# Cross attention with three score banks and one projection bank in place of two and two

## The chip, the cores and the metric

The kernel is one launch on one core of a Trainium2 chip. The metric is the device time of that launch in microseconds (us). TensorE (PE, with its weight loads as PEld), VectorE (DVE), ScalarE (ACT) and GpSimdE (POOL) run own instruction streams in order, and wait for each other with counting semaphores; SyncE (SP) issues most of the DMAs.

## The reference

One decoder layer on x of 8 x 256 tokens and width 256: a Mamba block, a cross attention to a context, and a block of self attention and a mixture of four experts, each added to x. The change lies in the cross attention alone:

```
qh, kh, vh = proj_heads(q, Wq), proj_heads(k, Wk), proj_heads(v, Wv)     # 16 heads of 64
scores = einsum('bhqd,bhkd->bhqk', qh, kh) + attn_mask                    # 256 x 256 a head
probs  = softmax(scores, axis=-1)
ctx    = einsum('bhqk,bhkd->bhqd', probs, vh)
out    = einsum('bse,de->bsd', ctx, Wo)
```

q is the layer norm of x, k and v are the context.

## The kernel before

Tokens are worked through in NG = 4 groups of 512 (two batch rows). Each group passes `stage_mamba`, `stage_cross`, `stage_attention`; the experts follow once for all. So `stage_cross` runs four times, and each run is a block of its own at whose start and end the engines meet.

Products that need accuracy are split: every operand is a high part (rounded, type fp32r) and a low part (the rest), and `split_matmul` (L96) issues three matmuls, on L99, L100 and L101. A projection is two such splits, six matmuls of 512 columns. Its result lies in one of the eight PSUM banks of 512 numbers a partition; ACT copies the high part out, and DVE then subtracts it from the bank to get the low part. Only then is the bank free.

The 16 heads are taken in ET = 8 pairs j. For a pair, `project(j, 0)` makes q and `project(j, 1)` makes k. `place` (L999) is ACT's copy of the high part: for q two instructions of 64 rows (L1006), for k one (L1012). `place_low` (L1100) is DVE's low part: for q two instructions into ql, for k one into kl, all on L207. SP then moves the parts by DMA (L848, L853, L857) to where both heads of the pair can use them.

There are NHD = 32 turns n, one for a head and a batch row. PE's loop is on L969: in turn n it issues

- `scores(n + 3)` (L897, matmuls on L908 and L910), into one of the S2 banks,
- `turn(n)`, four transposes of the normalised probabilities (L922), into a T2 bank,
- in even turns `values(n // 2 - 1)` (L934), the product with v for the two heads of turns n - 2 and n - 1,
- in every second turn a projection of a later pair (`next_projection`, L820), and from turn 24 on parts of the output projection (`project_out`, L938).

DVE's loop (L1124): `masked(n)` adds the mask and takes the row extreme (L1079), then `invert(n - 1)` (L1085), then `place_low` of a projection, `place` of odd turns' transposed probabilities from T2 to pt (L1091), and `low` of the heads (L207). ACT's loop (L1042): two exponentials (L1046), `place` of a projection, `place_probs` of even turns (L1027), `high` of the heads (L1020); in the first group also a few rounded weights (L1060). POOL normalises (L864). Both copies into pt wait until `values` of the turns before has read pt: `place_probs(n)` and DVE's `place(n)` wait for `values_ready` to reach n // 2.

Before, PJ is two banks, `ps[0]` for q and `ps[3]` for k: `project(j, which)` waits for the low part of the same kind of pair j - 1, and projections come in odd turns. S2 is `ps[1]` and `ps[2]`.

Of the kernel before, what the change touches and what calls it, by code (L numbers as in the profile page):

```python
# [20 lines left out]
QT = S // P  # L21
# [747 lines left out]
def stage_cross(nc, ctx, g, W, RAWS, K, XN, XG, CX, KL, ps, s, w, last):  # L769
    with ExitStack() as own:  # L770
# [20 lines left out]
        pt = sb("pt", [P, 2, 2 * S])  # L791
        first_heads = sb("first_heads", [P, 2, ET // 2, GN], FR)

        PJ, S2, T2, O2 = (ps[0], ps[3]), ps[1:3], ps[4:6], ps[6:8]
        ident = K["const"][:, C_ID:C_ID + P]
        NU = ET * 2
        NHD = 2 * NU
        NV = GT * 2


        RB = [bank[:, i * D:(i + 1) * D] for bank in PJ for i in range(QT)]
        SIZE = {n: W[n][0].shape[1] * W[n][0].shape[2] for n in LATE}
        SPLIT = pieces([n for n in LATE if n not in IN_MAMBA], SIZE) if g == 0 else []
        block = own.enter_context(nc.Block())
# [8 lines left out]

        def bank_of(j, which):

            return (*O2, *T2)[2 * j + which] if j < 2 else PJ[which]

        def projected(j, which):

# [1 line left out]

        def next_projection(n):

            if n % 4 == 1 and n // 4 + 2 < ET:
                return n // 4 + 2, 0
            if n % 4 == 3 and n // 4 + 3 < ET:
                return n // 4 + 3, 1
            return None

# [48 lines left out]
        def _(pe):  # L878
            def project_v(n):

                bank = ps[n % 4]
                pe.wait_ge(s["v_placed_by_scalar"], n - 3)
                project_values(pe, bank, n, c, W).then_inc(s["v_projected"], 1)

            def project(j, which):

                if j == 2:
                    pe.wait_ge(*((s["v_placed_by_scalar"], NV - 2) if which == 0 else (s["v_placed_by_vector"], 2)))
                elif j > 2:
                    pe.wait_ge(s[("q_low", "k_low")[which]], j)  # L890
                w, x = (W["wq"], (uh, ul)) if which == 0 else (W["wk"], c)
                for k in range(KD):
                    ins = split_matmul(pe, bank_of(j, which)[:], [a[:, k, j * P:(j + 1) * P] for a in w],
                                       [a[:, k, :] for a in x], k == 0, k == KD - 1)
                ins.then_inc(s["qk_projected"], 1)

            def scores(n):  # L897
                u, hp = n // 2, n % 2
                j, b = u // 2, u % 2
                if b == 0 and hp == 0:  # L900
                    pe.wait_ge(MQ[j % 2], 32 * (j // 2 + 1))
                    pe.wait_ge(MK[j % 2], 64 * (j // 2 + 1))
                    pe.wait_ge(ML[j % 2], 64 * (j // 2 + 1))
                if n >= 2:
                    pe.wait_ge(s["scores_masked"], 2 * (n - 1))
                for qt in range(QT):
                    out = S2[n % 2][:, qt * S:(qt + 1) * S]
                    pe.matmul(out, qst[:, j % 2, hp, tokens(b, qt)], klst[j % 2][:, hp, b * S:(b + 1) * S],  # L908
                              start=True, stop=False)
                    ins = pe.matmul(out, qst[:, j % 2, hp, tokens(b, qt)], kst[:, j % 2, hp, b * S:(b + 1) * S],  # L910
                                    start=False, stop=True)
                ins.then_inc(s["scores_ready"], 1)
# [25 lines left out]
            def project_out(b, k):  # L938

                pe.wait_ge(s["heads_low"], 2 * k + b + 1)  # L940
                if k == 0:
                    pe.wait_ge(s[("q_low", "k_low")[b]], ET)
                    if g == 0 and b == 0:
                        pe.wait_ge(w["cross_low"], 2)
                for i, t in enumerate(range(b * QT, (b + 1) * QT)):
                    ins = split_matmul(pe, RB[t], [heads(part, k)[:, t * P:(t + 1) * P] for part in range(2)],
                                       [w[:, k, :] for w in W["wo"]], k == i == 0, k == ET - 1 and i == QT - 1)
                if k == ET - 1:
                    ins.then_inc(s["out_projected"], 1)
# [19 lines left out]
            for n in range(NHD + 1):  # L969
                if n + AHEAD < NHD:  # L970
                    scores(n + AHEAD)
                if n < NHD:
                    turn(n)
                if n == NHD:
                    project_out(1, 4)
                    project_out(1, 5)
                if n >= 2 and n % 2 == 0:
                    values(n // 2 - 1)
                if next_projection(n):
                    project(*next_projection(n))  # L980
                if 24 <= n < 31:
                    project_out(0, n - 24)
                if NHD - 2 <= n < NHD:
                    project_out(1, 2 * (n - NHD + 2))
                    project_out(1, 2 * (n - NHD + 2) + 1)
# [4 lines left out]
        @block.scalar  # L990
        def _(act):
            def place_v(n):
                t, half, bank = n // 2, n % 2, ps[n % 4]
                if n >= 4:
                    act.wait_ge(s["v_projected"], n - 3)
                act.activation(va[:, t, half * 8:half * 8 + 8, :], bank[:].rearrange("p (h d) -> p h d", h=8),
                               ACT.Copy).then_inc(s["v_placed_by_scalar"], 1)
# [24 lines left out]
            def place_probs(n):  # L1022

                act.wait_ge(s["probs_turned"], n + 1)
                if n >= 2:
                    act.wait_ge(s["values_ready"], n // 2)
                act.activation(pt[:, 0, :], T2[0][:], ACT.Copy).then_inc(s["probs_placed_by_scalar"], 1)  # L1027
# [11 lines left out]
            place_v(6)  # L1039
            place(1, 0)  # L1040
            place(1, 1)
            for n in range(2 * NU + 4):  # L1042
                if n < NHD:
                    for qt in range(QT):
                        act.wait_ge(s["scores_masked"], 2 * n + qt + 1)
                        act.activation(pp[:, n % PB, qt, :], pp[:, n % PB, qt, :], ACT.Exp, bias=nm[:, n % PB, qt:qt + 1],  # L1046
                                       scale=-1.0, accum_out=sums[:, n % PB, qt:qt + 1]).then_inc(s["probs_exp"], 1)
                if n == 1:
                    place(2, 1)
                elif n >= AHEAD and next_projection(n - AHEAD):  # L1050
                    place(*next_projection(n - AHEAD))
                if n >= AHEAD and n - AHEAD < NHD and (n - AHEAD) % 2 == 0:
                    place_probs(n - AHEAD)
                if n >= 5 and n % 2 == 1:
                    high((n - 5) // 2)
                if n % 4 == 3 and n // 4 < len(SPLIT):
                    i = n // 4
                    name, k = SPLIT[i]
                    act.wait_ge(w[f"{name}_in"], 16)
                    act.activation(piece_of(W[name][0], name, k, SIZE[name]), piece_of(RAWS[name], name, k, SIZE[name]),  # L1060
                                   ACT.Copy).then_inc(w["cross_high"], 1)

        @block.vector
        def _(dve):
            ch = Chain(dve, s["chain"])

            def place_v(n):
                t, half, bank = n // 2, n % 2, ps[n % 4]
                dve.wait_ge(s["v_projected"], n - 3)
                dve.tensor_copy(va[:, t, half * 8:half * 8 + 8, :],  # L1070
                                bank[:].rearrange("p (h d) -> p h d", h=8)).then_inc(s["v_placed_by_vector"], 1)

            def masked(n):
                b = n // 2 % 2
                dve.wait_ge(s["scores_ready"], n + 1)
                if n >= PB:
                    dve.wait_ge(s["probs_turned"], n - PB + 1)
                for qt in range(QT):
                    dve.tensor_tensor_reduce(out=pp[:, n % PB, qt, :], in0=S2[n % 2][:, qt * S:(qt + 1) * S],  # L1079
                                             in1=mask[:, b * QT + qt, :], scale=-1.0, scalar=3e38, op0=ALU.add,  # L1080
                                             op1=ALU.min, accum_out=nm[:, n % PB, qt:qt + 1]).then_inc(s["scores_masked"], 1)

# [38 lines left out]
            place_v(7)  # L1121
            place_low(1, 0)
            place_low(1, 1)
            for n in range(2 * NU + 5):  # L1124
                if n < NHD:
                    masked(n)
                if 1 <= n <= NHD:
                    invert(n - 1)
                if n == 3:
                    place_low(2, 1)  # L1130
                elif n >= AHEAD + 1 and next_projection(n - AHEAD - 1):
                    place_low(*next_projection(n - AHEAD - 1))
                if n >= AHEAD and n - AHEAD < NHD and (n - AHEAD) % 2:
                    place(n - AHEAD)
                if n >= 6 and n % 2 == 0:
                    low((n - 6) // 2)
# [1054 lines left out]
```

## Time and profile before

| what | value |
|---|---|
| time, median of 3 runs | 1342.0 us (1341.4 to 1343.88) |
| the profiled execution | 1341.4 us, its span 1339.6 us |
| PE busy | 1189.9 us, 89% of the span |
| DVE, ACT, POOL busy | 893.1, 688.7, 439.6 us (67%, 51%, 33%) |
| largest groups of `stage_cross` | POOL L864 133.0 us, ACT L1046 127.9, DVE L1079 97.8, PE L922 78.2, PE L908 73.9, PE L934 69.4 |
| chain that ended last | PE bank on L99, L100, L101 5% each |

A share of busy time says which engine is scarce on the whole; what a change of order is worth is read where that engine waits or does not. In a row of the trace the first number is the start in us from the start of the span, the second how long it took; `[1.07 <-PE bank L101]` at its end is idle time of that engine ahead of it, and who ended it. Matmuls are pipelined: the step from one start to the next is the time that PE gives to one, and their own durations overlap.

### The profile page before, as it was taken

Reading aid. Unit: us, or ns where it says so; the run is one execution under the profiler, and the core shown is the slowest. Engines: PE = TensorE matmul, PEld = TensorE weight load, DVE = VectorE, ACT = ScalarE, POOL = GpSimd, SP = SyncE. Lnnn points to the kernel's source line nnn. Section 1 sums busy time; section 2 is a strip of 40 time slices with the busy share of each in tenths; the row PEclk is TensorE's granted clock in tenths of the full one; section 3 lists DMA queues with packets and bytes.
Section 4 is the critical chain, followed back from the end, with each engine's and each line's share of the span. In section 5 each row is a group of like instructions: output and inputs, shape, how many; then the busy total and the mean of one; then the engine's idle time right before and its main releaser. Section 6 shows DMA issues by size and latency. Waiting matters only on the chain. (4 is left out here: it accounts for less than half of the span.)

```text
span 1339.6 us, 24169 instructions
## 1 busy us (share of the span) xinstructions
PE 1189.9 (89%) x7674; PEld 1005.6 (75%) x7674; DVE 893.1 (67%) x2863; ACT 688.7 (51%) x1759; POOL 439.6 (33%) x469
## 2 busy tenths in 40 slices
PE   5888988989899899889989989898995589999997
PEld 4676778957677797677778867677894568888886
DVE  6766757767575677666767766585687875555553
ACT  4638816653585475537717663684575123323322
POOL 2306515140243431314415140242430283333332
PEclk9988999989999999999999989899997599999999
DMA  6016500010561001026400010651701012222221
GB/s 259 1 41 150 126 17 1 1 63 1 120 153 43 17 2 64 1 59 149 109 17 1 1 63 1 144 139 49 284 2 35 12 21 40 33 40 41 33 40 24
DMA packets 45657, 80.30 MB, mean 60 GB/s; under 512 B 8448, under 2 KB 18176, under 8 KB 45024
## 3 DMA queue, kind: packets, MB, share of 16 engines
q1 hardware_dynamic: 37376, 69.19, 19.1%
q0 software_dynamic: 6720, 9.18, 4.3%
q8 instruction: 66, 1.08, 0.4%
q10 hardware_dynamic: 1440, 0.39, 0.2%
q14 instruction: 55, 0.45, 0.1%
HBM read 28.01 MB, written 8.78 MB: 27 GB/s over the span
## 5 line engine op out<-in xcount | busy, mean ns | idle before, releaser
L864 POOL TENSOR_TENSOR b_pp<-b_pp,b_rc 128x512 f32<-128x512 f32 x128 | 133.0, 1042 | 249.6 <-DVE b_rc L1085 249.5
L1046 ACT ACTIVATE b_pp<-b_pp,b_nm 128x256 f32<-128x256 f32 x256 | 127.9, 501 | 38.2 <-DVE b_nm L1079 37.3
L1079 DVE CUSTOM_DVE_ANT_0 b_pp<-bank,mask 128x256 f32<-128x256 f32 x256 | 97.8, 421 | 60.5 <-PE bank L910 59.7
L1367 PE MATMUL bank<-c_v,c_pt 128*128 128x68 f32 x768 | 102.1, 269 | 4.4 <-DVE c_pt L1603 4.0
L1791 POOL DMA_INDIRECT out<-e_ys,e_ids x35 | 56.4, 1612 | 144.9 <-DVE e_ys L2034 144.7
L1367 PEld LDWEIGHTS bank<-c_v,c_pt 128*128 128x128 f32 x768 | 97.3, 191 | 8.1 <-DVE c_pt L1603 7.2
L1905 ACT ACTIVATE e_th<-bank 128x512 f32<-128x512 f32 x35 | 21.0, 601 | 153.7 <-PE bank L101 153.7
L99 PE MATMUL bank<-e_up_low,e_xh 128*128 x210 | 90.1, 429 | 7.6 <-DVE e_xl L207 6.0
L1270 POOL TENSOR_SCALAR c_qv<-c_rot,const 128x512 fp32r<-128x512 f32 x48 | 74.3, 1568 | 64.4 <-ACT c_rot L1483 64.4
L1345 PE MATMUL bank<-c_kv,c_qv 128*128 128x128 f32 (+1 forms) x512 | 89.1, 298 | 0.0
L1595 DVE CUSTOM_DVE_ANT_0 c_pp<-bank,const 128x128 f32<-128x128 f32 (+1 forms) x256 | 79.9, 349 | 11.2 <-PE bank L1345 10.8
L908 PE MATMUL bank<-k_low_twice,b_qst 128*128 128x256 f32 x256 | 73.9, 312 | 15.0 <-DMA b_qst<-b_ql 13.4
L101 PE MATMUL bank<-e_up_high,e_xh 128*128 x210 | 84.3, 401 | 0.0
L100 PE MATMUL bank<-e_up_high,e_xl 128*128 x210 | 83.8, 399 | 0.0
L922 PE MATMUL bank<-const,b_pp 128*128 128x128 f32 x512 | 78.2, 276 | 2.7 <-POOL b_pp L864 2.7
L196 PE MATMUL bank<-identr 128*128 128x512 f32 x184 | 54.2, 445 | 28.9 <-PEq L770 16.1
L2017 DVE SCALAR_TENSOR_TENSOR e_th<-e_th,bank 128x512 f32<-128x512 f32 x70 | 38.7, 554 | 59.5 <-ACT e_th L1905 52.4
L908 PEld LDWEIGHTS bank<-k_low_twice,b_qst 128*128 128x128 f32 x256 | 49.6, 194 | 37.1 <-DMA b_qst<-b_ql 16.0
L1507 ACT ACTIVATE c_pp<-c_pp,c_nm 128x128 f32<-128x128 f32 x128 | 51.4, 402 | 48.9 <-DVE c_nm L1595 48.3
L934 PE MATMUL bank<-b_pt,b_va 128*64 128x256 f32 x512 | 69.4, 392 | 1.5 <-issue 1.5
L1355 PE MATMUL bank<-const,c_pp 128*128 128x128 f32 x384 | 63.3, 274 | 5.4 <-ACT c_pp L1510 5.4
L196 PEld LDWEIGHTS bank<-identr 128*128 128x128 f32 x184 | 38.2, 216 | 39.0 <-issue 16.8
(410 smaller groups left out, 3646.0 us busy)
## 6 DMA issues: line engine op xcount, KB each, us to landing
b_kst<-b_kh SPq DMA_DIRECT2D x128, 128.0 KB, 2.3
k_low_twice<-b_kl SPq DMA_DIRECT2D x128, 128.0 KB, 2.4
b_qst<-b_ql SPq DMA_DIRECT2D x64, 128.0 KB, 2.3
raw_up<-in_w SPq DMA_DIRECT2D x4, 768.0 KB, 10.1
raw_down<-in_w SPq DMA_DIRECT2D x4, 768.0 KB, 11.8
XN<-in_x SPq DMA_DIRECT2D x5, 512.0 KB, 3.3
context<-in_ctxT SPq DMA_DIRECT2D x4, 512.0 KB, 5.9
mask<-in_mask SPq DMA_DIRECT2D x4, 512.0 KB, 6.3
```

Source lines behind the costliest of these rows:

```text
L99: pe.matmul(out, ah, bl, start=start, stop=False)
L100: pe.matmul(out, al, bh, start=False, stop=False)
L101: return pe.matmul(out, ah, bh, start=False, stop=stop)
L196: pe.matmul(bank[:].rearrange("p (a b) -> p a b", b=P), K["identr"][:], K["identr"][:].unsqueeze(1).to_broadcast([P, GN // P, P]), start=T ...
L864: pool.tensor_tensor(pp[:, n % PB], pp[:, n % PB], rc[:, n % PB].unsqueeze(2).to_broadcast([P, QT, S]), ALU.mult).then_inc(s["probs_normal ...
L908: pe.matmul(out, qst[:, j % 2, hp, tokens(b, qt)], klst[j % 2][:, hp, b * S:(b + 1) * S], start=True, stop=False)
L922: ins = pe.transpose(T2[n % 2][:, kt * S + qt * P:kt * S + (qt + 1) * P], pp[:, n % PB, qt, kt * P:(kt + 1) * P], ident)
L1046: act.activation(pp[:, n % PB, qt, :], pp[:, n % PB, qt, :], ACT.Exp, bias=nm[:, n % PB, qt:qt + 1], scale=-1.0, accum_out=sums[:, n % PB, ...
L1079: dve.tensor_tensor_reduce(out=pp[:, n % PB, qt, :], in0=S2[n % 2][:, qt * S:(qt + 1) * S], in1=mask[:, b * QT + qt, :], scale=-1.0, scala ...
L1345: ins = pe.matmul(SB[n % 3][:, qt * P:qt * P + w], qv[:, m % 2, r, at:at + P], kv[:, m % 2, part, b * S:b * S + w], start=part == 0, stop= ...
L1367: ins = pe.matmul(OB[u % 2][:, at:at + AKV * AVW], pt[:, n % 4, i * P:(i + 1) * P], v[:, b * QT + kt].rearrange("p a b -> p (a b)"), start ...
L1595: dve.tensor_tensor_reduce(out=pp[:, n % 4, w], in0=SB[n % 3][:, w], in1=causal[:, (QT - 1 - qt) * P:QT * P], scale=-AD ** -0.5, scalar=3e ...
```

## The change

Projections now share one bank, PJ = `ps[0]`, and scores have three, S3 = `ps[1]` to `ps[3]`. With that:

- q of a pair is projected in turns 0, 4, 8, ... 20 and k in turns 2, 6, ... 18, each one turn earlier than before, ahead of `values` and not behind it. Each waits for the low part of the projection that had the bank last: q of pair j for `k_low` j + 1, k of pair j for `q_low` j.
- `scores(n)` waits for `masked(n - 3)` where it waited for `masked(n - 2)`.
- ACT's `place_probs` stands at the head of its turn, ahead of the exponentials and the copy of the projection. Of a projection, the copy by ACT and the low part by DVE come in the same relation to the turn as before, so one turn earlier.
- The low part of k of pair 2 is taken by DVE in turn 2 (was 3), parts of the output projection start in turn 23 (was 24), and the residual is read from `ps[0]` and `ps[3]` as before.

```diff
-        PJ, S2, T2, O2 = (ps[0], ps[3]), ps[1:3], ps[4:6], ps[6:8]
+        PJ, S3, T2, O2 = ps[0], ps[1:4], ps[4:6], ps[6:8]
...
-            if n % 4 == 1 and n // 4 + 2 < ET:
+            if n % 4 == 0 and n // 4 + 2 < ET:
                 return n // 4 + 2, 0
-            if n % 4 == 3 and n // 4 + 3 < ET:
+            if n % 4 == 2 and n // 4 + 3 < ET:
                 return n // 4 + 3, 1
...
-                if j == 2:
-                    pe.wait_ge(*((s["v_placed_by_scalar"], NV - 2) if which == 0 else (s["v_placed_by_vector"], 2)))
-                elif j > 2:
-                    pe.wait_ge(s[("q_low", "k_low")[which]], j)
+                if j >= 2:
+                    if which == 0:
+                        pe.wait_ge(s["k_low"], j + 1)
+                    elif j >= 3:
+                        pe.wait_ge(s["q_low"], j)
...
-                if n >= 2:
-                    pe.wait_ge(s["scores_masked"], 2 * (n - 1))
+                if n >= 3:
+                    pe.wait_ge(s["scores_masked"], 2 * (n - 2))
...
                 if n < NHD:
                     turn(n)
+                if next_projection(n):
+                    project(*next_projection(n))
                 if n == NHD:
                     project_out(1, 4)
                     project_out(1, 5)
                 if n >= 2 and n % 2 == 0:
                     values(n // 2 - 1)
-                if next_projection(n):
-                    project(*next_projection(n))
-                if 24 <= n < 31:
-                    project_out(0, n - 24)
+                if 23 <= n < 30:
+                    project_out(0, n - 23)
...
-            for n in range(2 * NU + 4):
+            for n in range(NHD + AHEAD + 1):
+                if n >= AHEAD and n - AHEAD < NHD and (n - AHEAD) % 2 == 0:
+                    place_probs(n - AHEAD)
                 if n < NHD:
...
                 elif n >= AHEAD and next_projection(n - AHEAD):
                     place(*next_projection(n - AHEAD))
-                if n >= AHEAD and n - AHEAD < NHD and (n - AHEAD) % 2 == 0:
-                    place_probs(n - AHEAD)
...
-                if n == 3:
+                if n == 2:
                     place_low(2, 1)
```

PE around a projection of q (pair 3), before; L922 is `turn`, L99 to L101 the projection, L908 and L910 `scores`, L934 `values`:

```order
L922 MATMUL bank<-const,b_pp 128x128 [waits b_probs_placed_by_vector,b_probs_normalised]
L922 MATMUL bank<-const,b_pp 128x128 x3
L99 MATMUL bank<-ul,wq_high 128x512 [waits b_q_low]
L100 MATMUL bank<-uh,wq_low 128x512
L101 MATMUL bank<-uh,wq_high 128x512
L99 MATMUL bank<-ul,wq_high 128x512
L100 MATMUL bank<-uh,wq_low 128x512
L101 MATMUL bank<-uh,wq_high 128x512
L908 MATMUL bank<-k_low_twice_60,b_qst 128x256 [waits b_scores_masked]
L910 MATMUL bank<-b_kst,b_qst 128x256
L908 MATMUL bank<-k_low_twice_60,b_qst 128x256
```

and after the change (two lines were added above, so L923, L935, L909, L911 are the same lines):

```order
L923 MATMUL bank<-const,b_pp 128x128 [waits b_probs_placed_by_scalar,b_probs_normalised]
L923 MATMUL bank<-const,b_pp 128x128 x3
L99 MATMUL bank<-ul,wq_high 128x512 [waits b_k_low]
L100 MATMUL bank<-uh,wq_low 128x512
L101 MATMUL bank<-uh,wq_high 128x512
L99 MATMUL bank<-ul,wq_high 128x512
L100 MATMUL bank<-uh,wq_low 128x512
L101 MATMUL bank<-uh,wq_high 128x512
L935 MATMUL bank<-b_pt,b_va 64x256 [waits b_probs_placed_by_vector,b_probs_placed_by_scalar]
L935 MATMUL bank<-b_pt,b_va 64x256 x3
L909 MATMUL bank<-k_low_twice_60,b_qst 128x256 [waits b_k_low_moved_even,b_scores_masked,b_k_moved_even,b_q_moved_even]
```

The projection has moved from behind an odd turn, where `scores` follow it, to behind an even one, where `values` follow it, and it waits for the k ahead of it in place of the q.

ACT around the same copy of q (L1006, now L1010), before; L1046 (L1052) are the exponentials, L1012 (L1016) the copy of k, L1027 (L1031) `place_probs`, L1020 (L1024) the heads, L1060 a weight:

```order
L1046 ACTIVATE b_pp,b_sums<-b_pp,b_nm 128x256 [waits b_scores_masked] x2
L1027 ACTIVATE b_pt<-bank 128x512 [waits b_values_ready,b_probs_turned]
L1020 ACTIVATE b_first_heads<-bank 128x256 [waits b_values_ready]
L1060 ACTIVATE wo_high<-raw_wo 128x1024 [waits w_wo_in]
L1046 ACTIVATE b_pp,b_sums<-b_pp,b_nm 128x256 [waits b_scores_masked] x2
L1006 ACTIVATE b_qst<-bank 64x512 [waits b_scores_ready,b_qk_projected]
L1006 ACTIVATE b_qst<-bank 64x512
L1046 ACTIVATE b_pp,b_sums<-b_pp,b_nm 128x256 [waits b_scores_masked] x2
```

and after:

```order
L1052 ACTIVATE b_pp,b_sums<-b_pp,b_nm 128x256 [waits b_scores_masked] x2
L1031 ACTIVATE b_pt<-bank 128x512 [waits b_values_ready,b_probs_turned]
L1052 ACTIVATE b_pp,b_sums<-b_pp,b_nm 128x256 [waits b_scores_masked] x2
L1010 ACTIVATE b_qst<-bank 64x512 [waits b_scores_ready,b_qk_projected]
L1010 ACTIVATE b_qst<-bank 64x512
L1062 ACTIVATE wo_high<-raw_wo 128x1024 [waits w_wo_in]
L1024 ACTIVATE b_first_heads<-bank 128x256 [waits b_values_ready]
L1052 ACTIVATE b_pp,b_sums<-b_pp,b_nm 128x256 [waits b_scores_masked] x2
L1031 ACTIVATE b_pt<-bank 128x512 [waits b_values_ready,b_probs_turned]
```

`place_probs`, which waits for `values_ready`, stood behind the copies of q and k and now stands ahead of them and of two exponentials.

## Rows read from the trace of the kernel before

**Rows 1.** Windows: after a wait, around another, the body of a cross stage.

```profile
core 0: us, PE busy (x) PEld busy (x) DVE busy (x) ACT busy (x) POOL busy (x), PEclk, DMA share, GB/s
107.30:112.60 5.30, 5.27 (x18) 4.69 (x19) 1.55 (x6) 1.91 (x6) 3.07 (x2) 0.50 0.78 181
326.00:334.00 8.00, 6.62 (x41) 5.70 (x40) 7.18 (x31) 0.00 (x0) 0.06 (x1) 1.00 0.00 0
114.20:159.38 45.18, 45.18 (x311) 35.58 (x309) 36.69 (x138) 40.72 (x122) 26.89 (x25) 1.00 0.59 138
```

**Rows 2.** Waits of PE over the span: total, times, longest, in us.

```profile
PE bank L908 <- DMA b_qst<-b_ql: 13.4, 6, 3.2
PE bank L99 <- DVE a_yl L207: 4.1, 3, 1.4
```

**Rows 3.** Timeline of PE, one period of four turns.

```profile
118.64 0.39 PE L908 MATMUL bank<-k_low_twice,b_qst 128*128 128x256 f32 x1
...
119.57 0.48 PE L99 MATMUL bank<-ul,wq_high 128*128 128x512 f32 x1
...
122.04 1.08 PE L934 MATMUL bank<-b_pt,b_va 128*64 128x256 f32 x8
123.06 0.38 PE L908 MATMUL bank<-k_low_twice,b_qst 128*128 128x256 f32 x1
...
123.63 0.60 PE L922 MATMUL bank<-const,b_pp 128*128 128x128 f32 x4
123.99 0.48 PE L99 MATMUL bank<-context_low,wk_high 128*128 128x512 f32 x1
...
125.46 0.28 PE L908 MATMUL bank<-k_low_twice,b_qst 128*128 128x256 f32 x1
...
128.41 0.48 PE L99 MATMUL bank<-ul,wq_high 128*128 128x512 f32 x1
```

**Rows 4.** Timeline of PE where two turns follow without anything between.

```profile
159.02 0.60 PE L922 MATMUL bank<-const,b_pp 128*128 128x128 f32 x4
159.38 0.37 PE L908 MATMUL bank<-k_low_twice,b_qst 128*128 128x256 f32 x1
...
159.94 0.27 PE L922 MATMUL bank<-const,b_pp 128*128 128x128 f32 x1
```

**Rows 5.** Timeline of ACT and DVE in the same period.

```profile
118.81 0.60 ACT L1027 ACTIVATE b_pt<-bank 128x512 f32<-128x512 f32 x1
119.31 0.38 ACT L1020 ACTIVATE b_first_heads<-bank 128x256 fp32r<-128x256 f32 x1
...
120.52 0.51 ACT L1046 ACTIVATE b_pp<-b_pp,b_nm 128x256 f32<-128x256 f32 x1
...
121.50 1.19 ACT L1006 ACTIVATE b_qst<-bank 64x512 fp32r<-64x512 f32 x2
...
122.72 1.39 DVE L207 SCALAR_TENSOR_TENSOR b_ql<-bank,b_qst 64x512 fp32r<-64x512 f32 x2 [0.15 <-ACT b_qst L1006]
...
125.66 0.60 ACT L1012 ACTIVATE b_kh<-bank 128x512 fp32r<-128x512 f32 x1
...
126.14 0.42 DVE L1079 CUSTOM_DVE_ANT_0 b_pp<-bank,mask 128x256 f32<-128x256 f32 x1 [0.22 <-PE bank L910]
...
126.91 0.67 DVE L207 SCALAR_TENSOR_TENSOR b_kl<-bank,b_kh 128x512 fp32r<-128x512 f32 x1
...
129.03 0.67 DVE L1091 COPY b_pt<-bank 128x512 f32<-128x512 f32 x1
```

**Rows 6.** Timeline, first turns of the stage.

```profile
103.49 0.66 PE L922 MATMUL bank<-const,b_pp 128*128 128x128 f32 x4 [0.67 <-POOL b_pp L864]
...
106.16 0.69 DVE L207 SCALAR_TENSOR_TENSOR b_kl<-bank,b_kh 128x512 fp32r<-128x512 f32 x1 [0.83 <-DMA k_low_twice<-b_kl]
...
107.33 0.58 PE L908 MATMUL bank<-k_low_twice,b_qst 128*128 128x256 f32 x1 [3.19 <-DMA b_qst<-b_ql]
```

**Rows 7.** Timeline of PE, turn 25.

```profile
163.27 0.38 PE L908 MATMUL bank<-k_low_twice,b_qst 128*128 128x256 f32 x1 [0.38 <-DMA b_qst<-b_ql]
```

More of the change, by code:

```diff
@@ L798, in stage_cross @@
         NV = GT * 2
-        RB = [bank[:, i * D:(i + 1) * D] for bank in PJ for i in range(QT)]
+        RB = [bank[:, i * D:(i + 1) * D] for bank in (PJ, S3[2]) for i in range(QT)]
         SIZE = {n: W[n][0].shape[1] * W[n][0].shape[2] for n in LATE}
@@ L814, in bank_of @@
         def bank_of(j, which):
-            return (*O2, *T2)[2 * j + which] if j < 2 else PJ[which]
+            return (*O2, *T2)[2 * j + which] if j < 2 else PJ
         def projected(j, which):
@@ L879, in project_v @@
             def project_v(n):
-                bank = ps[n % 4]
+                bank = (PJ, *S3)[n % 4]
                 pe.wait_ge(s["v_placed_by_scalar"], n - 3)
@@ L903, in scores @@
                     pe.wait_ge(ML[j % 2], 64 * (j // 2 + 1))
-                if n >= 2:
-                    pe.wait_ge(s["scores_masked"], 2 * (n - 1))
+                if n >= 3:
+                    pe.wait_ge(s["scores_masked"], 2 * (n - 2))
                 for qt in range(QT):
-                    out = S2[n % 2][:, qt * S:(qt + 1) * S]
+                    out = S3[n % 3][:, qt * S:(qt + 1) * S]
                     pe.matmul(out, qst[:, j % 2, hp, tokens(b, qt)], klst[j % 2][:, hp, b * S:(b + 1) * S],
@@ L941, in project_out @@
                 if k == 0:
-                    pe.wait_ge(s[("q_low", "k_low")[b]], ET)
-                    if g == 0 and b == 0:
-                        pe.wait_ge(w["cross_low"], 2)
+                    if b:
+                        pe.wait_ge(s["scores_masked"], 2 * (NHD - 2))
+                    else:
+                        pe.wait_ge(s["q_low"], ET)
+                        if g == 0:
+                            pe.wait_ge(w["cross_low"], 2)
                 for i, t in enumerate(range(b * QT, (b + 1) * QT)):
@@ L992, in place_v @@
             def place_v(n):
-                t, half, bank = n // 2, n % 2, ps[n % 4]
+                t, half, bank = n // 2, n % 2, (PJ, *S3)[n % 4]
                 if n >= 4:
@@ L1051, in _ @@
                     place(*next_projection(n - AHEAD))
-                if n >= AHEAD and n - AHEAD < NHD and (n - AHEAD) % 2 == 0:
-                    place_probs(n - AHEAD)
-                if n >= 5 and n % 2 == 1:
-                    high((n - 5) // 2)
                 if n % 4 == 3 and n // 4 < len(SPLIT):
@@ L1061, in _ @@
                                    ACT.Copy).then_inc(w["cross_high"], 1)
+                if n >= 5 and n % 2:
+                    high((n - 5) // 2)
         @block.vector
@@ L1067, in place_v @@
             def place_v(n):
-                t, half, bank = n // 2, n % 2, ps[n % 4]
+                t, half, bank = n // 2, n % 2, (PJ, *S3)[n % 4]
                 dve.wait_ge(s["v_projected"], n - 3)
@@ L1078, in masked @@
                 for qt in range(QT):
-                    dve.tensor_tensor_reduce(out=pp[:, n % PB, qt, :], in0=S2[n % 2][:, qt * S:(qt + 1) * S],
+                    dve.tensor_tensor_reduce(out=pp[:, n % PB, qt, :], in0=S3[n % 3][:, qt * S:(qt + 1) * S],
                                              in1=mask[:, b * QT + qt, :], scale=-1.0, scalar=3e38, op0=ALU.add,
@@ L1123, in _ @@
             place_low(1, 1)
-            for n in range(2 * NU + 5):
+            for n in range(NHD + AHEAD + 2):
                 if n < NHD:
@@ L1128, in _ @@
                     invert(n - 1)
-                if n == 3:
+                if n == 2:
                     place_low(2, 1)
-                elif n >= AHEAD + 1 and next_projection(n - AHEAD - 1):
+                elif n > AHEAD and next_projection(n - AHEAD - 1):
                     place_low(*next_projection(n - AHEAD - 1))
```

## The prediction

> **What bounds the kernel now.** I read the windows of one stage first, then the list of waits of PE, then the timeline of PE and of ACT and DVE over four turns. In the body of a cross stage PE is busy for all of 45.18 us, at full clock [rows 1]. A period of four turns, from one projection of q (Q) to the next, takes PE 128.41 - 119.57 = 8.84 us [rows 3], and nothing in it is a wait. ACT, DVE and POOL are late nowhere there, so nothing done for them can shorten the period; a new wait of PE adds all of itself. What PE does lose in a cross stage is at its edges: 3.19 us for the DMA of q of pair 1 [rows 6], after which its matmuls run at half clock for 5.3 us, 0.50 in the granted clock (1.2 GHz, after 2.4) [rows 1], and 0.38 us for the DMA of q of pair 7 [rows 7]. The list of waits has the same two lines for all four stages together: 13.4 us in 6 waits [rows 2].
>
> **The start.** PE ends turn(0) at 103.49 + 0.66 = 104.15 and now wants Q of pair 2 before scores(4). That Q waits for k_low of pair 2. DVE begins it when the DMA of the k_low before has landed, 106.16, and ends at 106.85 [rows 6]; Q can start at 106.90, not in the middle of the idle time but 0.43 us before its end. Since the same work follows in another order, the gain is 0.43. It could be more only if k_low came earlier, and that is bound by the same DMAs on SP, whose number and order do not change. At most Q (1.4 us) would fit in the gap.
>
> **The body.** With one bank, every projection waits until the low part of the one before has left it. I lay the turns out from the end of Q (time 0, in turn 4m), with these steps from the trace. PE: values 1.02 (122.04 to 123.06), scores behind values 0.57, turn 0.36, a projection 1.47 (all [rows 3]), scores behind turn 0.56 [rows 4]. PE comes to the next k (K, turn 4m+2) at 1.02 + 0.57 + 0.36 + 0.56 + 0.36 = 2.87.
>
> What K waits for is q_low. Its chain begins at values, since ACT now has place_probs ahead of the rest, and place_probs(4m) waits for values_ready 2m, that is for the values which stand behind Q in the same turn. Steps: values done at 1.02; place_probs starts 0.17 later (118.64 to 118.81) and holds ACT for 0.50 (to 119.31); two exponentials 0.98 (120.52 to 121.50); the copy of q 1.19, and DVE starts 0.03 after it (121.50 to 122.72); q_low 1.39 [rows 5]; and PE's start 0.05 after that (an estimate, from the 0.03 between ACT's end and DVE's start). Sum 0.17 + 0.50 + 0.98 + 1.22 + 1.39 + 0.05 = 4.31, so K starts at 5.33. PE waits 5.33 - 2.87 = **2.46 us**.
>
> K to the next Q is the same with the copy of k, 0.60, and k_low 0.67 [rows 5]: 0.17 + 0.50 + 0.98 + 0.63 + 0.67 + 0.05 = 3.00 after values, so 4.02 against PE's 2.87: **1.15 us**. Nothing else on ACT is in the way in either case: the heads' copy and the first group's rounded weights stand behind the copy of the projection. Queued behind each wait of PE are the values of its turn, and behind these place_probs; the loop closes on itself, and the period becomes 8.84 + 2.46 + 1.15 = 12.45.
>
> How many: Q in turns 0, 4, ... 20, K in turns 2, 6, ... 18. So five waits for q_low and five for k_low in a stage. The first for q_low is shorter, as turn 0 has no values: DVE's masked(4) is the last link, behind scores(4): 0.57 + 0.20 + 0.77 (masked pair and invert, 126.14 to 126.91 [rows 5]) + 1.39 + 0.05 = 3.0, against 1.85 for PE; 1.1 at full clock and about 0.2 if PE is still at half. I take 0.65.
>
> Turn 22 has values but no K ahead of them. They need pt of turn 21, which DVE copies (0.67, as at 129.03 [rows 5]) behind q_low of pair 7: 5.28 + 0.67 + 0.05 = 6.00 against 2.87: **3.13 us**. The wait for the DMA of pair 7, 0.38 [rows 7], goes: q is projected a turn earlier and PE comes later. The third bank of scores buys nothing, as PE waits for masked only once a stage and then stands at turn(0) behind POOL anyhow [rows 6]. project_out a turn earlier is the same work; its heads are ready by several turns; it counts nothing, at worst a few tenths.
>
> **The clock.** After 3.19 us of waiting it fell to half; around a wait of 1.4 us [rows 2] it stayed at 1.00 [rows 1]. Five waits of a stage now lie between these, 2.46 to 3.13. If none of them brings the clock down the cost is nothing; if each costs what the one at the start does, half of 5.3 us, it is 13.2 us a stage. A part of the slow work lies in time in which PE would wait anyhow. I take three drops of 1.2 us, half of K and values: 3.6.
>
> **Sum.** A stage: -0.43 + 0.65 + 4 x 2.46 + 5 x 1.15 + 3.13 - 0.38 + 3.6 = 22.2 us. Four stages: 88.6. The profiled execution took 1341.4 us (1339.6 of span and 1.8 around it), 0.6 below the median of the runs: 1341.4 + 88.6 = 1430.0, against 1342.0.
>
> **Rivals.**
>
> A. *The chain is shorter.* If place_probs were no link, because its wait had been met by the time ACT comes to it, the chain to q_low would run over DVE alone, where q_low stands behind masked(4m+4): 1.02 + 0.57 + 0.20 + 0.77 + 1.39 + 0.05 = 4.00 against 2.87, 1.13 each; to k_low 3.28, 0.41 each; turn 22 1.8. A stage: -0.43 + 0.65 + 4 x 1.13 + 5 x 0.41 + 1.8 - 0.38 = 8.2, four 33: 1374. For it speaks only that I may have misplaced a wait; against it, values(2m-1) are issued behind Q, and ACT's stream has the wait in front of the copy.
>
> B. *The clock stays low.* If the repeated waits hold the clock at half from turn 2 to turn 20, PE's 8.84 become 17.68 a period, with the waits nearly swallowed (2.87 becomes 5.0 or so against 5.33). Five periods of 17.68 + 0.6 in place of 8.84 cost 47 us, with the edges 49 a stage: 1342 + 196, some 1538. Against it: PE would be busy nearly throughout, and after 107.3 it came back from half clock while just as busy [rows 1].
>
> The Trainium skill ("TensorE: Matmul & The Clock Gate", the section on a second failure mode, by cycling through PSUM banks) says that short idles between groups of matmuls can make the clock swing between its two levels. By that rule the clock term would be nearer to its upper end, 13.2 a stage, and the time about 1341.4 + 4 x (22.2 - 3.6 + 13.2) = 1469. The row with 1.4 us of waiting does not agree, the one with 3.19 does.
>
> C. *Faster.* If low parts came in time, because ACT and DVE have slack in sum (40.72 and 36.69 of 45.18 us busy [rows 1]), the body would keep its 8.84. Then what is left is the start: Q wholly in the shadow of the DMA, 1.4, 0.38 at turn 25, and, where PE's idle then is short enough to keep the clock, half of 5.3: 4.4 a stage, 1324. It decides from 0.17 + 0.50 + 0.98 + ... being no more than 1.85 where it is 4.31; both engines work in order, so their sum of slack does not help.
>
> D. *No change:* a body that waits about as much as the edges gain, 0.8 to 4.4 us a stage. Nothing speaks for it beyond an error in both directions.
>
> **How the numbers follow.** The forecast 0.73, with its own range 1395 to 1460; A 0.14; B, with the mean cases up to it, 0.05; C 0.05; D 0.03. The range from 1368 to 1462 leaves out C, D, and B, and a few per cent at each end of the forecast. Within 0.2% is about what a measurement of this kernel can tell from no change. Faster 0.05, same 0.03, slower 0.92.
>
> **What would show it.** In the profile after: PE's first matmul of K (L99 with wk_high) waits for DVE's b_ql 2.3 to 2.6 us, four times a stage; its first of Q waits for b_kl 1.0 to 1.3, five times; values of turn 22 wait about 3.1 for b_pt; the period is near 12.4; ACT's place_probs is what waits for values in every even turn. The wait for the DMA b_qst stays in turn 1 at about nothing, as k_low takes its place with 2.7 us. The clock shows 0.50 in some stretches of 3 to 5 us of the body. It is wrong if the period is near 8.84, if the chain to q_low starts at masked (A), or if PE's clock in the body is 0.50 throughout (B).

## The result: 1442.6 us, 7% slower

| | before | changed |
|---|---|---|
| median | 1342.94 us (4 runs, 1341.4 to 1344.95) | 1442.62 us (4 runs, 1437.43 to 1445.52) |
| ratio | | 1.0737, 95% interval 1.0697 to 1.0777 |
| span of the profiled execution | 1339.6 us | 1440.6 us |
| the four cross stages, first transpose to first residual | 96.8, 95.3, 95.9, 95.8 us | 119.2, 120.9, 118.9, 122.4 us |

The forecast was 1430.0, with its own range 1395 to 1460 inside a wider one of 1368 to 1462. Of the 101.0 us between the two spans 97.5 lie in the four cross stages. The other 3.5 lie outside them, where the change edits nothing: the profiled execution of before has 955.7 us there, changed 959.3, and the experiments below 957.7 to 962.9.

The windows of the first cross stage, of before and then of changed (the columns as in [rows 1]):

```profile
86.41:183.25 96.84, 91.83 (x604) 74.11 (x605) 60.54 (x220) 68.40 (x197) 41.00 (x37) 0.96 0.47 110
```

```profile
85.34:204.50 119.16, 97.89 (x604) 75.18 (x605) 62.19 (x220) 67.35 (x197) 41.16 (x37) 0.94 0.38 89
```

PE does the same 604 instructions. Its idle time goes from 5.0 to 21.3 us, and its busy time grows by 6.1, some of it the slower matmuls at half clock, some the ends of matmuls ahead of a wait, which the trace counts as busy (an idle time shown as 2.22 us is 2.46 by the starts, see below). The waits of PE in that stage, changed (us in total, times, longest); the counterpart over the span is [rows 2]:

```profile
PE bank L99 <- DVE b_ql L207: 9.5, 5, 2.2
PE bank L99 <- DVE b_kl L207: 7.3, 6, 2.7
...
PE bank L935 <- issue: 3.0, 1, 3.0
PE bank L923 <- POOL b_pp L864: 1.3, 1, 1.3
```

The line of the DMA of q, 13.4 us in [rows 2], is gone; two lines of low parts and one of values (released by "issue" here; the row of b_pt below shows by whom) have taken its place. PE's timeline, the start of the stage and the body, the counterpart of [rows 6] and [rows 3]:

```profile
105.81 0.50 PE L99 MATMUL bank<-ul,wq_high 128*128 128x512 f32 x1 [2.74 <-DVE b_kl L207]
...
110.26 0.60 PE L923 MATMUL bank<-const,b_pp 128*128 128x128 f32 x4
111.47 0.50 PE L99 MATMUL bank<-context_low,wk_high 128*128 128x512 f32 x1 [0.62 <-DVE b_ql L207]
...
115.58 0.60 PE L923 MATMUL bank<-const,b_pp 128*128 128x128 f32 x4
117.10 0.50 PE L99 MATMUL bank<-ul,wq_high 128*128 128x512 f32 x1 [0.92 <-DVE b_kl L207]
...
118.68 1.08 PE L935 MATMUL bank<-b_pt,b_va 128*64 128x256 f32 x8
119.69 0.38 PE L909 MATMUL bank<-k_low_twice,b_qst 128*128 128x256 f32 x1
...
121.18 0.60 PE L923 MATMUL bank<-const,b_pp 128*128 128x128 f32 x4
124.00 0.50 PE L99 MATMUL bank<-context_low,wk_high 128*128 128x512 f32 x1 [2.22 <-DVE b_ql L207]
...
129.62 0.50 PE L99 MATMUL bank<-ul,wq_high 128*128 128x512 f32 x1 [0.92 <-DVE b_kl L207]
...
174.44 0.60 PE L923 MATMUL bank<-const,b_pp 128*128 128x128 f32 x4
178.03 1.98 PE L935 MATMUL bank<-b_pt,b_va 128*64 128x256 f32 x8 [2.99 <-issue]
```

From one projection of q (Q) to the next it is 129.62 - 117.10 = 12.52 us where it was 8.84; the projection of k (K) lies between. And ACT and DVE in the same turns, the counterpart of [rows 5]:

```profile
119.87 0.60 ACT L1031 ACTIVATE b_pt<-bank 128x512 f32<-128x512 f32 x1 [2.29 <-PE bank L935]
120.36 0.50 ACT L1052 ACTIVATE b_pp<-b_pp,b_nm 128x256 f32<-128x256 f32 x1
...
121.35 1.18 ACT L1010 ACTIVATE b_qst<-bank 64x512 fp32r<-64x512 f32 x2
...
122.56 1.39 DVE L207 SCALAR_TENSOR_TENSOR b_ql<-bank,b_qst 64x512 fp32r<-64x512 f32 x2 [0.92 <-ACT b_qst L1010]
...
177.23 0.69 DVE L1095 COPY b_pt<-bank 128x512 f32<-128x512 f32 x1
```

Read it as one chain: PE is through with values at 119.69, place_probs starts at 119.87, the exponentials at 120.36, the copy of q at 121.35, q_low runs from 122.56 to 123.95, and K starts at 124.00. ACT waits 2.29 us for values at the head of the turn, with the copy of q queued behind. The last row is the copy of pt of turn 21, which ends at 177.9 and releases the values at 178.03.

### The profile page after: what moved, and what is told of

It reads as the page before. It is cut to its first block and busy times, and to the rows that moved or that the text cites. A ratio compares the mean times of both kernels' runs of the same rounds, so it can differ in the third digit from the quotient of the medians.

```text
span 1440.6 us, 24169 instructions
## 1 busy us (share of the span) xinstructions
PE 1225.9 (85%) x7674; PEld 1017.5 (71%) x7674; DVE 900.3 (62%) x2863; ACT 681.3 (47%) x1759; POOL 439.4 (30%) x469
## 5 line engine op out<-in xcount | busy, mean ns | idle before, releaser
L1083 DVE CUSTOM_DVE_ANT_0 b_pp<-bank,mask 128x256 f32<-128x256 f32 x256 | 97.5, 419 | 118.0 <-PE bank L911 117.9
L1052 ACT ACTIVATE b_pp<-b_pp,b_nm 128x256 f32<-128x256 f32 x256 | 127.0, 500 | 13.9 <-DVE b_nm L1083 13.5
L1031 ACT ACTIVATE b_pt<-bank 128x512 f32<-128x512 f32 x64 | 38.3, 598 | 156.7 <-PE bank L935 156.7
L99 PE MATMUL bank<-e_up_low,e_xh 128*128 x210 | 90.6, 432 | 7.7 <-DVE e_xl L207 6.2
L935 PE MATMUL bank<-b_pt,b_va 128*64 128x256 f32 x512 | 77.4, 427 | 12.3 <-issue 11.9
L101 PE MATMUL bank<-e_up_high,e_xh 128*128 x210 | 84.5, 402 | 0.0
L923 PE MATMUL bank<-const,b_pp 128*128 128x128 f32 x512 | 79.7, 280 | 5.4 <-POOL b_pp L864 5.4
L196 PE MATMUL bank<-identr 128*128 128x512 f32 x184 | 56.1, 457 | 28.9 <-PEq L770 16.1
L909 PE MATMUL bank<-k_low_twice,b_qst 128*128 128x256 f32 x256 | 78.4, 328 | 0.0
L911 PE MATMUL bank<-b_kst,b_qst 128*128 128x256 f32 x256 | 69.3, 292 | 0.0
```

The costliest lines, as they stand in the source:

```text
L99: pe.matmul(out, ah, bl, start=start, stop=False)
L101: return pe.matmul(out, ah, bh, start=False, stop=stop)
L923: ins = pe.transpose(T2[n % 2][:, kt * S + qt * P:kt * S + (qt + 1) * P], pp[:, n % PB, qt, kt * P:(kt + 1) * P], ident)
L935: ins = pe.matmul(O2[u % 2][rows, 0:S], va[:, b * QT + kt, 2 * j + hp, :], pt[:, hp, kt * S:(kt + 1) * S], start=kt == 0, stop=kt == QT - 1)
L1083: dve.tensor_tensor_reduce(out=pp[:, n % PB, qt, :], in0=S3[n % 3][:, qt * S:(qt + 1) * S], in1=mask[:, b * QT + qt, :], scale=-1.0, scala ...
```

## The experiments

The theory: three orders within a turn make the loss, not the shared bank alone. Q ahead of values puts values at the head of the chain; place_probs ahead of ACT's copy of the projection makes it a link; projections in even turns put DVE's low part ahead of the copy into pt that the same turn's values need. Its rivals: the shared bank costs by itself; the third score bank matters. Each ratio is against runs of the kernel before made beside that experiment (medians 1341.5 to 1343.1).

**e1: place_probs behind the copy again.**

```
ACT, turn n:
-   place_probs(n - 3)
    exponentials(n)
    place(projection)
+   place_probs(n - 3)
```

> The changed kernel with one thing undone: ACT's place_probs stands behind the exponentials and the copy of the projection again. Theory (the chain to q_low starts at the values behind Q, through place_probs): with place_probs out of the chain, q_low is 1.13 us late in place of 2.46 and k_low 0.41 in place of 1.15, turn 22 waits 1.8 in place of 3.1; 8.2 us a stage, some 1375 us, and the clock is nearly undisturbed. Rival (the shared bank costs what it costs, whatever ACT's order): no change, 1442 us. In the trace PE's wait for b_ql falls from 2.2 to about 0.9 us by the theory.

Measured 1381.81 us, 1.0287 (1.0253 to 1.0320). 61 us of the 100 are gone. In the body:

```profile
127.90 0.50 PE L99 MATMUL bank<-ul,wq_high 128*128 128x512 f32 x1 [0.19 <-DVE b_kl L207]
...
133.49 0.50 PE L99 MATMUL bank<-context_low,wk_high 128*128 128x512 f32 x1 [0.77 <-DVE b_ql L207]
...
138.37 0.50 PE L99 MATMUL bank<-ul,wq_high 128*128 128x512 f32 x1 [0.18 <-DVE b_kl L207]
```

The waits are those of the shorter chain (0.77 where 2.22 was, 0.19 where 0.92 was). So the link through place_probs is shown. The time is 7 us more than expected, but not in the cross stages: the four of them take 417.2 us against 383.9 before, 33.3 more where the theory has 33. The 7 us lie outside the stages (962.9 against 955.7 us), where the edit changes nothing.

**e2: values ahead of the projection again.**

```
PE, even turn:  scores, turn
-   project, values
+   values, project
```

> The changed kernel with PE's order in a turn undone: values ahead of the projection. Theory: the chain to q_low (4.3 us from values) then runs beside Q, scores, turn, scores, turn and the next values (5.3 us), so PE does not wait for q_low or k_low in the body at all. What is left is DVE's copy into pt, which stands behind q_low (1.7 us late for the values of turns 2, 6, ... 22) and k_low (0.9 late for turns 4, 8, ... 20): 6 x 1.66 + 5 x 0.92 - 0.8 = 13.8 us a stage, some 1397 us. Rival (with one bank each projection must wait for the last, wherever values stand): PE still waits for b_ql and b_kl, near 1442. A second rival: with no wait for low parts everything is as before, 1342.

Measured 1395.65 us, 1.0394 (1.0364 to 1.0425), within 2 us of the theory. No projection waits in the body (one does at the start, 2.7 us for k_low, as in changed); values do:

```profile
124.37 1.08 PE L935 MATMUL bank<-b_pt,b_va 128*64 128x256 f32 x8 [1.66 <-issue]
...
129.70 1.08 PE L935 MATMUL bank<-b_pt,b_va 128*64 128x256 f32 x8 [0.82 <-issue]
```

Expected were 1.66 and 0.92. That a shared bank must make the projections of the body wait is refuted; that all is then as before is refuted too.

**e4: the third score bank taken away.**

```
-        PJ, S3, T2, O2 = ps[0], ps[1:4], ...     scores(n) in S3[n % 3], waits for masked(n - 3)
+        PJ, S3, T2, O2 = ps[0], ps[1:3], ...     scores(n) in S3[n % 2], waits for masked(n - 2)
```

> The changed kernel with two score banks (ps[1], ps[2]) and the third left idle; all else as changed. Theory: the third bank buys nothing, since the score bank is free long before it is wanted; the same time as the changed kernel, 1442 us within 3. Rival: the third bank covers part of the waits, and without it they grow, 0.5 us a turn or 1500 us.

Measured 1444.05 us, 1.0729 (1.0675 to 1.0783), the same as changed. The bank that the change buys with the shared one is worth nothing in time.

**e8: the changed order with the old banks.**

```
-        PJ, S3 = ps[0], ps[1:4]
+        PJ, S3 = (ps[0], ps[3]), ps[1:3]        and each kind waits for its own low part, as before
```

> The changed kernel's order of turns on all engines, but with the banks of the kernel before: q in ps[0], k in ps[3], two score banks. This leaves the cost of the order alone. Theory: no wait for q_low or k_low by projections, but DVE's pt copy stands behind q_low and k_low in the same even turn: about 1.7 us before values in turns 2, 6, ... and 0.65 in the others, some 13 us a stage, 1395 us. Rival (the order costs nothing, the shared bank all): 1342 us. Rival (the bank costs nothing, the order all): 1442 us.

Measured 1383.43 us, 1.0306 (1.0272 to 1.0339). Values wait, projections don't:

```profile
122.20 1.08 PE L934 MATMUL bank<-b_pt,b_va 128*64 128x256 f32 x8 [1.57 <-issue]
...
126.87 1.08 PE L934 MATMUL bank<-b_pt,b_va 128*64 128x256 f32 x8 [0.18 <-issue]
```

The order with the old banks costs 41 us, where I had put it at 52. Two things make the difference. Of the lesser wait I expected 0.65 and it is 0.33 by the starts (Q starts at 125.07, the values at 126.87, and a projection takes 1.47), 0.18 as shown. And at the start of the stage, which I had not counted, q of pair 2 has a free bank, so its projection falls into the idle time:

```profile
PE bank L908 <- DMA b_qst<-b_ql: 1.8, 1, 1.8
```

That wait was 3.19 [rows 6]. Both one-sided rivals fall.

**e9: the changed kernel with projections in odd turns.**

```
-            if n % 4 == 0 and n // 4 + 2 < ET:        -            if n % 4 == 2 and n // 4 + 3 < ET:
+            if n % 4 == 1 and n // 4 + 2 < ET:        +            if n % 4 == 3 and n // 4 + 3 < ET:
```

> The changed kernel (one projection bank, three score banks, place_probs first, projections ahead of values in a turn) with one thing undone: projections come in odd turns, q in 1, 5, ... 21 and k in 3, 7, ... 19. Theory: between Q and the K after it PE has scores, turn, values, scores, turn (2.95 us) and q_low follows 3.1 us after Q (masked(n + 1) stands right behind Q, no values are in the chain), so PE waits 0.2 to 0.4 us for q_low and not at all for k_low; DVE's pt copy has the projection's 1.47 us more, so values do not wait. 0.2 to 0.5 us a period, 1 to 2.5 a stage: 1342 + 4 to 10, some 1348 us. That says the shared bank costs under 10 us and the even turns the rest. Rival (the shared bank costs what e8 against the changed kernel shows, 60 us): 1400 us.

Measured 1350.28 us, 1.0057 (1.0042 to 1.0072). PE's waits in the first stage:

```profile
PE bank L909 <- DMA b_qst<-b_ql: 3.2, 1, 3.2
PE bank L99 <- DVE b_ql L207: 2.1, 3, 0.9
PE bank L923 <- POOL b_pp L864: 1.4, 1, 1.4
```

The shared bank, with projections in odd turns, costs 7 us; 2.1 us of waits for q_low stand in this stage. (e9 still has place_probs first and three score banks.) So the bank without the even turns costs 7, the order without the shared bank 41, both 100. Neither is most of it: half the loss arises from the two together. In even turns the low part is the last thing done, and with one bank it is also the first thing wanted. e1 and e2 show what makes that wait long: with place_probs or values out of the chain 61 and 47 us of the loss are gone, though the bank stays shared and the turns even.

**e7: one bank, even turns, the best order that I saw for them.**

```
PE, even turn:   scores, turn, values, project
DVE, even turn:  masked, invert, place (copy into pt), place_low       (was: place_low, place)
```

> The changed kernel (one projection bank, three score banks) with two orders changed: values ahead of the projection on PE, and DVE's copy into pt ahead of the low part of a projection. Theory: the chain to q_low (values, place_probs, exponentials, copy, low part: 4.3 us) runs beside 5.3 us of PE work, and pt is copied 3.5 us after values where PE wants it after 3.3; so no wait above 0.3 us is left in the body and the period is 8.84 again. With the edges -0.4 to -0.8 us a stage: 1340 us, 1336 to 1346. That says the order costs everything and the shared bank nothing. Rival (the shared bank costs by itself): 1360 us or more, with PE waiting for b_ql or b_kl in the body.

Measured 1359.70 us, 1.0124 (1.0101 to 1.0146): the expectation of 1340 missed, and its rival named this time (1360 or more, with a wait for b_ql in the body). The body has a wait before each values and one before each K:

```profile
120.14 0.60 PE L923 MATMUL bank<-const,b_pp 128*128 128x128 f32 x4
120.97 1.08 PE L935 MATMUL bank<-b_pt,b_va 128*64 128x256 f32 x8 [0.23 <-issue]
122.22 0.50 PE L99 MATMUL bank<-context_low,wk_high 128*128 128x512 f32 x1 [0.17 <-DVE b_ql L207]
...
125.94 1.08 PE L935 MATMUL bank<-b_pt,b_va 128*64 128x256 f32 x8 [0.23 <-issue]
...
131.90 0.50 PE L99 MATMUL bank<-context_low,wk_high 128*128 128x512 f32 x1 [0.17 <-DVE b_ql L207]
```

131.90 - 122.22 = 9.68 us a period, 0.84 over 8.84. By the starts, values come 0.83 us after the turn ahead of them (120.14 to 120.97) where before has 0.52 (121.52 to 122.04, the row below), so each of the two loses 0.31; K comes 1.25 us after values (120.97 to 122.22) where values take 1.02, so it loses 0.23. Together that is the 0.84 but for rounding: 0.62 of it for the copy of pt, which is order, and 0.23 for q_low, which is the shared bank. The expectation had named waits of up to 0.3 us and put them at nothing; in 20 periods they are 17 us. The turn ahead of values in before, its values at 122.04 in [rows 3]:

```profile
121.52 0.60 PE L922 MATMUL bank<-const,b_pp 128*128 128x128 f32 x4
```

In e7 DVE copies pt right behind masked(n), and masked(n) stands behind the scores of the odd turn:

```profile
119.43 0.42 DVE L1083 CUSTOM_DVE_ANT_0 b_pp<-bank,mask 128x256 f32<-128x256 f32 x1 [1.63 <-PE bank L911]
...
120.20 0.67 DVE L1095 COPY b_pt<-bank 128x512 f32<-128x512 f32 x1
```

In before and in e9 a projection in that odd turn gives the copy the time, and the values of the body do not wait.

**e5: matmuls that fill the waits.** This version has two score banks, as e4, so that `ps[3]` is free for matmuls whose results nobody reads.

```
+                    keep_busy(pe, ps[3], K, (0 if n == 0 else 4) if n % 4 == 0 else (2 if n == 2 else 10))
                     project(*next_projection(n))
+                if n == 22:
+                    keep_busy(pe, ps[3], K, 13)
```

> The changed kernel with two score banks, and matmuls on the idle bank ps[3] (128x512, identity, results read by nobody) in front of the projections and of the values of turn 22: 10 ahead of k, 4 ahead of q, 2 ahead of the first k, 13 in turn 22, sized from 0.22 us each to fit within the waits of 2.46, 1.15 and 3.13 us. Work is added and no wait is shortened; what changes is that PE is not idle in the body. Theory: the waits as a chain cost 18.6 us a stage whatever the clock, and what the changed kernel takes above that (1442 - 1342 - 74 = 26 us) is matmuls at half clock after the waits; with the clock kept up the time is 1342 + 74 = some 1417 us. Rival (the clock costs next to nothing because slow matmuls fall into waits): 1442. Rival (the added matmuls delay what follows): above 1442.

Measured 1421.84 us, 1.0596 (1.0571 to 1.0620): with 300 matmuls more, 21 us faster than changed. PE's granted clock over the core is 0.957 against 0.938, and in the body it is 1.00 in all four stages. The added matmuls (L196) delay nothing there: K starts 2.82 us after the turn, as it does in changed (121.18 to 124.00).

```profile
120.97 0.60 PE L923 MATMUL bank<-const,b_pp 128*128 128x128 f32 x4
121.32 2.52 PE L196 MATMUL bank<-identr 128*128 128x512 f32 x10
123.79 0.50 PE L99 MATMUL bank<-context_low,wk_high 128*128 128x512 f32 x1
```

In changed, K and values after a wait of 2.2 us, three times: the clock fell, stayed, fell (columns as in [rows 1]):

```profile
136.55:140.72 4.17, 4.17 (x14) 2.31 (x15) 1.86 (x7) 0.78 (x4) 2.34 (x2) 0.59 0.27 63
124.00:126.61 2.61, 2.61 (x15) 1.53 (x15) 1.86 (x7) 0.99 (x5) 2.61 (x2) 1.00 0.44 100
150.66:154.77 4.11, 4.11 (x14) 2.42 (x14) 1.86 (x7) 0.56 (x3) 1.57 (x2) 0.59 0.30 68
```

The same work takes 1.5 us more where the clock has gone down from 2.4 to 1.2 GHz after the wait. In the four stages of changed it fell after 11 of the 16 waits of 2.2 us, after 3 of the 4 waits of 3.0 us in turn 22, and after none of the 20 waits of 0.9 us. 14 drops at 1.5 are 21 us, about what the filled waits gave back. So some 80 us of the loss are the waits, and 20 the clock.

**g1 and g2: what was worth moving.** The largest idle time of a cross stage is before scores(4). In the kernel before, q of pair 2 has a free bank at that time, as e8 showed:

```
                 if n == 0:
+                    project(2, 0)          # ahead of turn(0); no longer in turn 1
                 turn(n)
```

> The kernel before with one step moved: the projection of q of pair 2 (its bank is free) ahead of turn(0), in place of turn 1, so that it lies in the idle time before turn(0) and before scores(4). Theory: PE's idle there (0.39 + 0.67 + 3.19 us) shrinks by 1.4 us, and the 1.4 to 2.7 us which that projection took afterwards at full or half clock are gone; if the clock still falls 1.4 to 2.7 us a stage are won, 1342 - 8 = 1334 us; if it does not fall another 1 to 2, 1328 us. Rival (the DMA of q of pair 1 ends the wait anyway and what follows is bound by ACT and DVE): 1342 us.

Measured 1334.65 us, 0.9932 (0.9907 to 0.9957). The wait is 2.67 us in place of 3.19 and the clock still falls.

g2 adds this order, on PE, and in ACT's and DVE's copies:

```
-   project_v(5), project_v(6), project_v(7), project(1, 0), project(1, 1), project(2, 1), scores(0), scores(1)
+   project_v(5), project(1, 0), project(1, 1), project_v(6), project_v(7), scores(0), scores(1), project(2, 1)
```

> The same, and pair 1 is projected ahead of the last two parts of v, with ACT's and DVE's copies in that order, and the first two scores ahead of k of pair 2. Theory: SP's ten DMAs of pair 1 start 2.8 us earlier, q of pair 1 lands at some 105 in place of 107.3 us, PE's idle in the first turns falls from 4.3 to 1 or 1.5 us and the clock stays up (2.65 us): 5 to 6 us a stage, 1320 us. Rival (the DMAs of pair 0 still hold the queue and the low parts' buffer, so pair 1 gains little): as the run before.

Measured 1327.24 us, 0.9884 (0.9864 to 0.9904): the wait is 1.45 us and the clock stays up. The gain is less than expected, since SP stands still for 1.7 us between two of its groups (97.21 + 2.38 to 101.26):

```profile
97.21 2.38 SPq L848 DMA_DIRECT2D b_kst<-b_kh  x4
101.26 2.38 SPq L853 DMA_DIRECT2D k_low_twice<-b_kl  x4
```

**g3: k of pair 1 ahead of its q.**

```
-            project(1, 0)          place(1, 0)        place_low(1, 0), place_v(7), place_low(1, 1)
-            project(1, 1)          place(1, 1)
+            project(1, 1)          place(1, 1)        place_low(1, 1), place_low(1, 0), place_v(7)
+            project(1, 0)          place(1, 0)
```

> g2_early_pair with k of pair 1 ahead of its q on PE, ACT and DVE, since SP moves k first and k_low need not wait for the landing of q of pair 0. Theory: the k_low DMAs of pair 1 no longer wait for k_low (a gap of 1.7 us on SP in g2), q of pair 1 lands at some 104 in place of 106.7 us and PE's last wait in the first turns, 1.45 us, goes: 1.5 us a stage less than g2, some 1321 us. Rival (ql, free only when q of pair 0 has landed, keeps q_low late, and DVE's copy of v is then late for k of pair 2): as g2, 1327.

Measured 1320.10 us, 0.9835 (0.9818 to 0.9853), the fastest version, and within 1 us of the theory. SP's queue runs through (start, us, what is moved):

```profile
95.26 2.53 SPq L848 DMA_DIRECT2D b_kst<-b_kh  x4
97.83 2.53 SPq L853 DMA_DIRECT2D k_low_twice<-b_kl  x4
100.41 1.25 SPq L857 DMA_DIRECT2D b_qst<-b_ql  x2
```

and the window of PE's first turns (columns as in [rows 1]):

```profile
100.00:112.00 12.00, 11.15 (x77) 8.96 (x75) 9.65 (x42) 11.83 (x39) 8.74 (x8) 1.00 0.69 160
```

## Why the prediction came out as it did

- *PE has no wait in the body, so a new wait adds all of itself.* Held: same 604 instructions, 16 us more idle in the first stage, and the period longer by 12.52 - 8.84 = 3.68 where the waits were put at 3.61.
- *The chain to q_low, 2.46 us.* From turn to K it is 124.00 - 121.18 = 2.82 us, 0.36 of them the turn: 2.46. Each link measured what it was put at. e1 shows that place_probs is one, e2 that values are its head.
- *The chain to k_low, 1.15.* 117.10 - 115.58 - 0.36 = 1.16.
- *Turn 22, 3.13.* 178.03 - 174.44 - 0.36 = 3.23 (2.99 as idle time), and the copy of pt is what ends it.
- *What the profile shows of it.* I announced waits of 2.3 to 2.6 and 1.0 to 1.3 us; the trace says 2.2 and 0.92, for the 0.25 us after a matmul's step which it counts as busy. The steps agree; the figures for idle time were named without that.
- *The start, -0.43.* From the stage's first transpose (86.41 and 85.34) to the first matmul of Q: 105.81 - 85.34 = 20.47 us, against 107.33 - 86.41 = 20.92 to scores(4) before: -0.45.
- *The first K, 0.65.* The trace shows 0.62 of idle; by the starts it is 111.47 - 110.26 - 0.36 = 0.85, 0.2 more than put. The DMA's 0.38 of turn 25 is gone, as put.
- *The clock, 3.6 us a stage.* This term was too small. Three drops a stage at 1.2 us were assumed, and nothing in the rows gave the three; there were 14 in four stages, at 1.5. In profiled executions the four cross stages take 383.9 us before, 481.3 changed and 459.3 in e5. So the clock is 22.0 us, 5.5 a stage, where 14.4 in all were forecast, and the waits are 75.4, where 74.2 were. The profiled executions lie 101.0 us apart, 12.4 more than the 88.6 of the sum: 7.6 are clock, 1.2 waits, and 3.5 lie outside the cross stages. The clock term was half as large again as forecast, and it is the one term of the sum that was clearly off.
- *The third bank buys nothing.* Held (e4); the wait of scores(2) for masked(0) that it removes, 0.39, only makes the next one longer (1.35 before turn(0), was 0.67 in [rows 6]). The first row is of before, the second of changed:

```profile
101.38 0.39 PE L908 MATMUL bank<-k_low_twice,b_qst 128*128 128x256 f32 x1 [0.39 <-DVE b_nm L1079]
```

```profile
102.41 0.66 PE L923 MATMUL bank<-const,b_pp 128*128 128x128 f32 x4 [1.35 <-POOL b_pp L864]
```

- Rival A (the chain over DVE alone, 1374) is what e1 built, at 1382. Rival B did not come: after each drop in the body the clock came back, mostly within 3 to 4 us, and e5 bounds the whole cost of the clock at some 22 us. The clock went down after 11 of 16 waits of 2.2 us and after none of 20 waits of 0.9. The Trainium skill ("TensorE: Matmul & The Clock Gate", the section on a second failure mode, by cycling through PSUM banks) tells of a kernel whose clock swings between its two levels when PE pauses between groups of matmuls; this trace agrees in kind. The price that the prediction put beside it, 13.2 a stage, was much too dear: it was 5.5.

## What to carry to other kernels

When two producers are put on one buffer, write down the whole loop from one's last reader to the other's first write, over every engine and with what stands ahead of each link in its queue; slack of each engine in sum says nothing. A projection, a copy and a product that share a turn should be spread so that the longest DVE step falls in the turn that has no consumer. And look first at the one wait that the profile shows (here 3.2 us for a DMA whose chain began too late): a projection moved into it gave 0.7% (g1), and starting that chain earlier as well brought this to 1.65% (g3), with no buffer at all.

## What the runs showed that I had not expected

Added work made the kernel faster: 300 matmuls of 128x512 in waits of 0.9 to 3 us took off 21 us of 1443. And waits of 2.2 us, of equal length and in equal surroundings, cost 0 or 1.5 us more according to whether the clock fell: in the first stage K and values took 2.61 us after one and 4.17 and 4.11 after two others. Waits of 1.5 to 1.7 us before values, in the first stages of e1, e2 and e8, left the clock at 1.00. Why some of the equal waits bring it down and others do not, these runs do not show.
